# Attention scores computed a second time with the keys in the partitions

### What does this kernel compute?

```python
q = (q_in @ wq + bq).reshape(b, s, H, DH).transpose(0, 2, 1, 3)      # H = 16, DH = 8, s = 128
k = (kv_in @ wk + bk).reshape(b, s, H, DH).transpose(0, 2, 1, 3)
v = (kv_in @ wv + bv).reshape(b, s, H, DH).transpose(0, 2, 1, 3)
scores = jnp.einsum('bhqd,bhkd->bhqk', q, k) / np.sqrt(DH)
if causal:
    scores = jnp.where(mask, scores, -jnp.inf)
attn = jax.nn.softmax(scores, axis=-1)
out = jnp.einsum('bhqk,bhkd->bhqd', attn, v)
out = out.transpose(0, 2, 1, 3).reshape(b, s, d) @ wo + bo
```

### Which lines change?

The scores are still computed with the queries in the partitions, but only for their maxima. The bank of a strip is then written anew with the keys in the partitions: for the self attention first a transposed mask, then per head a matmul with keys and queries exchanged, and then a matmul that adds the negated maximum of each query. For that, the maxima of all strips (padded to 32 columns each) are transposed by one matmul into a bank of the other batch and copied to `negmaxT` by ScalarE; a 0/1 tile `head_pick` picks the head's row and repeats it over the 128 key partitions. One exponential of 128x512 per strip then writes `probT` itself. The probability transposes and their copies are gone. The order within each engine's `attention` changes too. GpSimd builds the transposed mask, `head_pick` and the zero padding in the six layers ahead.

```diff
+GROUPS = ((0, 1, 2, 3),)
...
+    def transposed_mask():
+
+        pool.memset(m.maskT[:, :, :], 0.0).then_inc(s.maskT_set, 1)
+        pool.wait_ge(s.maskT_set, 1)
+        pool.affine_select(out=m.maskT[:, :, :], in_=m.maskT[:, :, :], compare_op=ALU.is_ge, fill=MASKED, base=0,
+                           pattern=[[0, HS], [1, P]], channel_multiplier=-1).then_inc(s.maskT_set, 1)
...
+    def head_columns():
...
+        pool.tensor_tensor(m.head_pick[:, :, :], columns, columns, ALU.mult).then_inc(s.head_pick_set, 1)
...
@@ VectorE, attention(b, t) @@
         score_max(b, t, 0)
+        score_max(b, t, 1)
         if before >= SELF:
             heads_out(other, before)
-        score_max(b, t, 1)
         score_max(b, t, 2)
+        score_max(b, t, 3)
         if before >= SELF:
             block_moments(other, before)
-        score_max(b, t, 3)
-        if before >= SELF:
             block_norm(other, before)
-        probs_out(b, t, 0)
         next_features(other, before)
-        probs_out(b, t, 1)
...
@@ ScalarE @@
     def softmax(b, t, r):
-        act.wait_ge(s.max_done[b], STRIPS * t + r + 1)
-        for j in range(HS):
-            h = HS * r + j
-            last = act.activation(m.prob[b][:, h, :], m.banks[b][:, r, P * j:P * j + P], ACT.Exp, bias=m.negmax[b][:, h:h + 1])
-        last.then_inc(s.exp_done[b], 1)
+
+        act.wait_ge(s.Z_done[b], STRIPS * t + r + 1)
+        act.activation(m.probT[b][:, HS * r:HS * r + HS, :], m.banks[b][:, r, :].rearrange("p (j n) -> p j n", j=HS), ACT.Exp)\
+           .then_inc(s.exp_done[b], 1)
+
+    def negmax_out(b, t, g):
...
+        act.wait_ge(s.NT_done[b], len(GROUPS) * t + g + 1)
+        act.activation(m.negmaxT[b][rows, :], tile(1 - b, 3)[rows, :], ACT.Copy).then_inc(s.negmaxT_ready[b], 1)
...
@@ ScalarE, attention(b, t) @@
         if before >= SELF:
             weighted(other, before)
+            heads(other, before)
+        negmax_out(b, t, 0)
+        if before < CROSS:
+            queries(other, before + 1)
         softmax(b, t, 0)
-        if before >= SELF:
-            heads(other, before)
         softmax(b, t, 1)
         softmax(b, t, 2)
         softmax(b, t, 3)
-        probs_out(b, t, 2)
-        if before < CROSS:
-            queries(other, before + 1)
         if before == CROSS:
             relu(other, 0)
-        probs_out(b, t, 3)
...
@@ TensorE @@
-    def probs(b, t, r):
+    def transposed_base(b, t, r):
+
+        if t == SELF:
+            pe.wait_ge(s.max_done[b], STRIPS * t + r + 1)
+            pe.wait_ge(s.maskT_set, 2)
+            pe.matmul(m.banks[b][:, r, :], m.ident_bf[:, :], m.maskT[:, :, :], start=True, stop=False, skip_group_check=True)
+
+    def transposed_scores(b, t, g):
+
+        pe.wait_ge(s.max_done[b], STRIPS * t + GROUPS[g][-1] + 1)
+        for j in range(HS):
+            for r in GROUPS[g]:
+                rows = slice(STRIP * r, STRIP * r + STRIP)
+                pe.matmul(m.banks[b][:, r, P * j:P * j + P], m.kT_heads[t][b][rows, j, :], m.qT[b][rows, :], start=t == CROSS and j == 0, stop=False,
+                          skip_group_check=True)
+
+    def transposed_negmax(b, t, g):
...
+        pe.matmul(tile(1 - b, 3)[rows, :], m.negmax[b][:, GROUPS[g][0]:GROUPS[g][-1] + 1, :].rearrange("p r c -> p (r c)"), m.ident[:, :],
+                  start=True, stop=True).then_inc(s.NT_done[b], 1)
+
+    def shifted_scores(b, t, g):
...
+        pe.wait_ge(s.negmaxT_ready[b], len(GROUPS) * t + g + 1)
+        for j in range(HS):
+            for r in GROUPS[g]:
+                rows = slice(STRIP * r, STRIP * r + STRIP)
+                last = pe.matmul(m.banks[b][:, r, P * j:P * j + P], m.head_pick[rows, j, :], m.negmaxT[b][rows, :], start=False, stop=True,
+                                 skip_group_check=True)
+                if j == HS - 1:
+                    last.then_inc(s.Z_done[b], 1)
...
@@ TensorE, attention(b, t) @@
         if before < SELF:
-            keep_warm(1, 3, 4)
-            keep_warm(1, 3, 4)
-            keep_warm(1, 3, 4)
+            keep_warm(1, 2, 4)
+            keep_warm(1, 2, 4)
+            keep_warm(1, 2, 1)
         if before >= SELF:
             weighted_back(other, before)
+        transposed_base(b, t, 0)
+        transposed_base(b, t, 1)
+        if before >= SELF:
             heads_back(other, before)
             attention_residual(other, before)
             attention_out(other, before)
-        probs(b, t, 0)
-        probs(b, t, 1)
+        transposed_base(b, t, 2)
+        transposed_negmax(b, t, 0)
+        transposed_base(b, t, 3)
+        transposed_scores(b, t, 0)
         next_features(other, before)
-        probs(b, t, 2)
+        shifted_scores(b, t, 0)
         next_projections(other, before)
-        probs(b, t, 3)
+        if before < CROSS:
+            score_bases(other, before + 1)
+            scores(other, before + 1)
         weighted(b, t, 0)
         weighted(b, t, 1)
         weighted(b, t, 2)
-        if before < CROSS:
-            score_bases(other, before + 1)
         weighted(b, t, 3)
-        if before < CROSS:
-            scores(other, before + 1)
```

More of the change, by code:

```diff
@@ L49 @@
 C_HEAD = C_BT + 2
-NCOLS = C_HEAD + HS
+C_PICK = C_HEAD + HS
+NCOLS = C_PICK + HS
 class Names:
@@ L131, in allocate @@
     m.v = [two(f"v{t}", [P, H, VW]) for t in (SELF, CROSS)]
-    m.negmax = two("negmax", [P, H])
-    m.prob = two("prob", [P, H, P])
+    m.negmax = two("negmax", [P, STRIPS, STRIP])
+    m.negmaxT = two("negmaxT", [P, P])
+    m.head_pick = sb("head_pick", [P, HS, P])
+    m.maskT = sb("maskT", [P, HS, P], BF16)
     m.probT = two("probT", [P, H, P])
@@ L168, in semaphores @@
         "w_att_in w1_in w2_in stored")
-    (s.ident_set, s.ident_bf_set, s.mask_set, s.half_set, s.ones_set, s.eps_set, s.bq_scaled_set, s.shift_set) = single(
-        "ident_set ident_bf_set mask_set half_set ones_set eps_set bq_scaled_set shift_set")
+    (s.ident_set, s.ident_bf_set, s.mask_set, s.half_set, s.ones_set, s.eps_set, s.bq_scaled_set, s.shift_set, s.head_pick_set, s.maskT_set, s.negmax_set) = single(
+        "ident_set ident_bf_set mask_set half_set ones_set eps_set bq_scaled_set shift_set head_pick_set maskT_set negmax_set")
     (s.w_center, s.w_outc_set, s.b_moments, s.b_outc_set, s.pick_set, s.fill_set, s.warm_done, s.std_done) = single(
@@ L189, in semaphores @@
         "F_done x1_ready base_ready aT_done xT_ready aQ_done qT_ready S_done")
-    (s.max_done, s.exp_done, s.PT_done, s.probT_ready, s.PV_done, s.o_recip_ready, s.o_ready, s.OT_done) = by_batch(
-        "max_done exp_done PT_done probT_ready PV_done o_recip_ready o_ready OT_done")
+    (s.max_done, s.exp_done, s.NT_done, s.negmaxT_ready, s.Z_done, s.PV_done, s.o_recip_ready, s.o_ready, s.OT_done) = by_batch(
+        "max_done exp_done NT_done negmaxT_ready Z_done PV_done o_recip_ready o_ready OT_done")
     (s.oT_ready, s.O_done, s.moments, s.rstd2_done, s.normed) = by_batch(
@@ L194, in semaphores @@
     (s.scaled_base, s.H_done, s.relu_done, s.D_done, s.late_ready, s.scaled_ready,
-     s.weightedT_ready, s.WT_done, s.probT_last_ready) = by_batch(
-        "scaled_base H_done relu_done D_done late_ready scaled_ready weightedT_ready WT_done probT_last_ready")
+     s.weightedT_ready, s.WT_done) = by_batch(
+        "scaled_base H_done relu_done D_done late_ready scaled_ready weightedT_ready WT_done")
     return s
@@ L262, in gpsimd_program @@
     pool.wait_ge(s.half_set, 1)
+    def transposed_mask():
[3 more added lines that the diff above has]
+                           pattern=[[0, HS], [1, P]], channel_multiplier=-1).then_inc(s.maskT_set, 1)
+        for b in range(B):
+            pool.memset(m.negmax[b][:, :, :], 0.0).then_inc(s.negmax_set, 1)
+    def head_columns():
+        columns = spread(m.col[:, C_PICK:C_PICK + HS], P)
+        pool.wait_ge(s.own_in, 16)
+        pool.tensor_tensor(m.head_pick[:, :, :], columns, columns, ALU.mult).then_inc(s.head_pick_set, 1)
     def power(b, l):
@@ L319, in gpsimd_program @@
                 context_values(b)
+        if k == 1:
+            transposed_mask()
+        if k == 6:
+            head_columns()
         if k == 4:
@@ L506, in score_max @@
         dve.wait_ge(s.S_done[b], STRIPS * t + r + 1)
-        dve.tensor_reduce(m.negmax[b][:, HS * r:HS * r + HS], m.banks[b][:, r, :].rearrange("p (j n) -> p j n", j=HS),
+        dve.tensor_reduce(m.negmax[b][:, r, 0:HS], m.banks[b][:, r, :].rearrange("p (j n) -> p j n", j=HS),
                           AX.X, ALU.max, negate=True).then_inc(s.max_done[b], 1)
[L510 to L513, removed]
+    def negmax_out(b, t, g):
+        rows = slice(STRIP * GROUPS[g][0], STRIP * GROUPS[g][-1] + STRIP)
+        dve.wait_ge(s.NT_done[b], len(GROUPS) * t + g + 1)
+        dve.tensor_copy(m.negmaxT[b][rows, :], tile(1 - b, 3)[rows, :]).then_inc(s.negmaxT_ready[b], 1)
     def heads_out(b, t):
@@ L592, in vector_program @@
     project_values(0)
+    dve.wait_ge(s.negmax_set, B)
```

(18 more changed lines are left out.)

### Where does the old version spend its time?

The page is one execution under the profiler, slowest core; times in us unless marked ns, Lnnn a source line. Parts: engine busy times, 40 slices in busy tenths (PEclk is TensorE's granted clock), DMA queues, the critical chain, the costliest instruction groups (busy, mean ns, idle before and its releaser), DMA issues.

```text
span 105.8 us, 1976 instructions; the slowest of 8 cores (104.6 to 105.8 us)
## 1 busy us (share of the span) xinstructions
PE 84.5 (80%) x651; PEld 62.1 (59%) x651; DVE 60.7 (57%) x213; ACT 61.3 (58%) x217; POOL 33.4 (32%) x89
## 2 busy tenths in 40 slices
PE   5986988988889888896797976887795789798820
PEld 3765875667757666574276534635544569497710
DVE  1065666676666765765196358538728905527672
ACT  3215557676576654753079549939949983454510
POOL 7773343420235324642500002301300501642510
PEclk9999999999999999999999999999999999999997
DMA  1988898000000000000000000000000000000001
GB/s 17 252 246 289 282 258 280 28 3 3 0 0 0 0 0 0 0 6 0 0 0 0 6 0 0 3 0 3 6 0 0 0 0 6 0 0 0 0 0 50
DMA packets 1606, 4.60 MB, mean 43 GB/s; under 512 B 182, under 2 KB 700, under 8 KB 1468
## 3 DMA queue, kind: packets, MB, share of 16 engines
q1 hardware_dynamic: 1440, 4.21, 13.7%
q10 hardware_dynamic: 156, 0.27, 1.1%
HBM read 4.34 MB, written 0.13 MB: 42 GB/s over the span
## 4 chain that ended last, share of the span: by engine, by line
PE 48%; DVE 23%; ACT 14%; issue 5%; DMA 4%; POOL 4%; DVEq 0%; POOLq 0%
PE psum L798 16%; PE psum L795 7%; ACT prob L719 6%; ACT ek L628 5%; PE psum L842 5%; DVE hT L416 4%; PE psum L948 4%; PE psum L967 4%; DMA own<-in_own 4%; DVE nkmax L421 3%; POOL rstd L337 3%; DVE negmax L507 3%; PE psum L1011 3%; DVE stats L492 2%; PE psum L954 2%
## 5 line engine op out<-in xcount | busy, mean ns | idle before, releaser
L719 ACT ACTIVATE prob<-psum,negmax 128x128 f32<-128x128 f32 x64 | 17.4, 423 | 9.0 <-DVE negmax L507 9.0
L507 DVE TENSOR_REDUCE negmax<-psum 128x4 f32<-128x512 f32 x16 | 10.3, 676 | 10.4 <-PE psum L948 10.4
L337 POOL TENSOR_TENSOR rstd<-mv,minus_half 128x1 f32<-128x1 f32 x9 | 5.0, 552 | 34.1 <-DVE mv L494 34.1
L267 POOL TENSOR_TENSOR rstd<-var,minus_half 128x1 f32<-128x1 f32 x12 | 6.6, 550 | 23.0 <-DVE var L392 23.0
L803 PE MATMUL psum<-fill 128*128 128x256 bf16 x77 | 11.9, 310 | 1.2 <-DVE fill L374 1.2
L628 ACT ACTIVATE ek<-psum,nkmax 128x128 f32<-128x128 f32 x12 | 4.4, 368 | 12.7 <-DVE nkmax L421 12.7
L954 PE MATMUL psum<-ident,prob 128*128 128x128 f32 x64 | 9.9, 278 | 1.1 <-ACT prob L719 0.7
L803 PEld LDWEIGHTS psum<-fill 128*128 128x128 bf16 x77 | 8.5, 112 | 3.7 <-DVE fill L374 1.2
L954 PEld LDWEIGHTS psum<-ident,prob 128*128 128x128 f32 x64 | 7.2, 141 | 2.5 <-ACT prob L719 2.5
L416 DVE TENSOR_SCALAR hT<-psum,own 128x128 f32<-128x128 f32 x12 | 4.9, 409 | 5.6 <-PE psum L795 5.6
L798 PE MATMUL psum<-w_layer,hT 128*128 128x128 f32 x24 | 5.9, 326 | 2.7 <-DVE hT L416 2.7
(11 more groups left out here) (130 smaller groups left out, 196.7 us busy)
## 6 DMA issues: line engine op xcount, KB each, us to landing
w_layer<-in_w_layer SPq DMA_DIRECT2D x1, 1024.0 KB, 8.9
w<-in_w SPq DMA_DIRECT2D x2, 512.0 KB, 15.1
row<-in_rows SPq DMA_DIRECT2D x1, 896.0 KB, 13.6
w_att<-in_w_att SPq DMA_DIRECT2D x1, 512.0 KB, 11.1
w_layer<-in_w_layer ACTq DMA_DIRECT2D x1, 256.0 KB, 4.6
w_layer<-in_w_layer SPq DMA_DIRECT2D x1, 256.0 KB, 6.0
own<-in_own SPq DMA_DIRECT2D x1, 144.0 KB, 4.3
context<-in_context SPq DMA_DIRECT2D x1, 128.0 KB, 9.6
```

The costliest lines, as they stand in the source:

```text
L267: pool.tensor_tensor(m.rstd[b][:, :], m.var[b][:, 1:2], m.minus_half[:, :], ALU.pow).then_inc(s.rstd_done[b], 1)
L337: pool.tensor_tensor(m.rstd2[b][:, :], m.mv[b][:, 1:2], m.minus_half[:, :], ALU.pow).then_inc(s.rstd2_done[b], 1)
L507: dve.tensor_reduce(m.negmax[b][:, HS * r:HS * r + HS], m.banks[b][:, r, :].rearrange("p (j n) -> p j n", j=HS), AX.X, ALU.max, negate=Tru ...
L719: last = act.activation(m.prob[b][:, h, :], m.banks[b][:, r, P * j:P * j + P], ACT.Exp, bias=m.negmax[b][:, h:h + 1])
```

### How fast was the old version?

| what | value |
|---|---|
| time, median of 2 runs | 109.06 us |
| the profiled execution's own time | 107.62 us |
| its span on the slowest core (core 4) | 105.8 us (all cores 104.6 to 105.8) |
| PE busy | 84.5 us, 80% |
| PE weight loads busy | 62.1 us, 59% |
| VectorE (DVE) busy | 60.7 us, 57% |
| ScalarE (ACT) busy | 61.3 us, 58% |
| GpSimd (POOL) busy | 33.4 us, 32% |
| granted TensorE clock, mean | 0.993 |
| chain that ended last, by engine | PE 48%, DVE 23%, ACT 14%, issue 5%, DMA 4%, POOL 4% |

### Faster or slower?

Slower: a run takes 9.1% more time than it did.

The changed kernel took 118.16 us (median of 2 runs, 117.87 and 118.44) against 109.06 us: a ratio of 1.091, 95% interval 1.083 to 1.100. Ratios leave out runs in which one die was disturbed, so some rest on two or three runs.

The account below looks back on a forecast made before the run. The prediction took a chain alternating between the two batches, not a busy engine, to bound the kernel where the change acts. Losses of 1.7 us per middle period, about 3 in the first and 2.9 in the last summed to 7.6: 116.7 us (113.5 to 120.0).

Parts of the forecast that it names:

- its 7.6 us: Whole kernel: the sum of the predicted losses in the first, middle and last periods of the attentions, giving 116.7 us.
- The exponentials leave the shadow of the norm and stand in series behind it: Attentions, ScalarE: the other batch's query scaling goes ahead of the exponentials, 2.4 us for four in a middle period.
- A middle period of 10.1 us, 1.7 more: Middle attentions, one batch's scaled queries to the other's: 10.1 us against 8.41, including 0.8 of unhidden shifting matmuls.
- About 3 more in the first period: First period: added matmuls delay the second batch's queries and its scores precede the first batch's weighting, about 3 us more.
- 2.9 more in the last: Last attention, queries to copy: 12.9 us instead of 10.0, from shift end near 9.3, exponentials 2.4 and ReLUs 1.1.
- Nothing in the layers: Layers ahead of the attentions: the prediction gave no term for them or for GpSimd's mask.
- The two sets of 32 small matmuls at about 1.27 us each: Each attention, TensorE: the added matmuls take about 1.27 us per set, judged by the weighting's 32.

### Why the prediction came close to the time, and where it was wrong

It said 116.7 us (113.5 to 120.0), and the time was 118.16. The direction held, and so did its main reason, that the attentions' chain gets longer. But that the sum came out is luck, as two errors cancel: all of its 7.6 us were put down to the attentions, which lost 4.3 us, and nothing to the layers ahead, which lost 0.95 us on a core with a full clock and 6.8 us on the slowest.

The main cause of the measured outcome has two parts.

- *The attentions' chain, 39.0 us instead of 34.7 on every core whose clock held.* With the mask moved out of the way and TensorE's idle times filled, every core kept its clock, and the kernel was still 5.1% slower (4.3 to 5.8); about 1 us of that lies outside this stage, and its cause is open. Leaving out the 32 matmuls of each attention that add the negated maxima (the shift) shortened this stage by 3.0 us; they stand ahead of the query projection, and in the last attention ahead of the exponentials. Halving the exponentials took 0.86 us from the last attention alone. The two savings need not add. The 1.35 us that remain without the shift, 0.81 of them in the last attention, were not taken apart.
- *GpSimd's mask, built in the layers at a step with no room for it.* It delays one norm, TensorE waits 0.71 us, and on five of eight cores the granted clock fell to half right after. The mask alone made the kernel before 3.4% slower, with its attentions unchanged. Building it four half steps later (two layers) took the loss from 9.1 to 5.9%. Eight fill matmuls in TensorE's two idle times kept the clock up with the mask where it was, and took the loss to 6.2% (5.0 to 7.4). Of the layers' loss they left only the delay of 0.95 us: so the clock, not the delay, is the larger part.

The steps of the prediction, one by one:

- *The exponentials leave the shadow of the norm and stand in series behind it.* Wrong for the first three attentions. They do start behind the queries, but beside the other batch's scores and the weighting on TensorE, which take as long. With half of each exponential left out, the periods stayed at 9.62, 9.18 and 9.11 us. The step looked for a new series on ScalarE, and counted only for the first period that TensorE now does the other batch's scores first, which makes the weighting wait in every one. It held in the last attention, where no queries follow and the halving took 0.86 us.
- *A middle period of 10.1 us, 1.7 more.* 9.12 us, 0.7 more. Four exponentials took 2.05 us, not 2.4, as each began before the one ahead had ended (0.60 us each, one every 0.48); and from the normalised output to the queries it was 5.2 us, not 4.9 and 0.8 more. That the projection waits for the shifting matmuls was right, but they are worth 0.47 us of this period (9.11 against 8.64 without them).
- *About 3 more in the first period.* From the first scores to the end of the first cross queries it was 18.70 us instead of 16.27: 2.4 more.
- *2.9 more in the last.* 11.2 us from the queries to the last copy instead of 10.0: 1.2 more. The shift ended 8.3 us after the queries, not near 9.3, a term that no row shows; the exponentials took 2.06 us, not 2.4. The terms as written, 9.3, 2.4 and 1.1, also add up to 12.8 and not 12.9.
- *Nothing in the layers.* The prediction had no term for the mask, although the change put 1.6 us of GpSimd work ahead of a norm that used to start 0.5 us after GpSimd's last fill. This is the step that failed outright.
- *The two sets of 32 small matmuls at about 1.27 us each.* 1.17 us each at full clock, so right to 0.1 us.

### What carries over to other kernels?

Freed work is worth nothing by itself: ScalarE gave up 12.7 us and the kernel lost 9.1 us, since it waits on a chain that alternates between batches, into which the change put TensorE work. Set-up work on an engine that looks idle has to be checked against that engine's next deadline, not against its share of the span; the same 1.6 us cost the kernel before 3.4% at one step, and the layers of the changed kernel nothing measurable four half steps later (46.7 to 47.1 us, as before). And where TensorE is kept at full clock by steady work, a new wait is priced twice: once for itself, and once for the clock it may lose.

### What had not been expected of the hardware

An idle time of 0.71 us and one of 0.27 us soon after were followed by a half clock on five cores, for some 20 us on the worst of them, while three with the same instructions and the same waits stayed at full speed; which core was hit worst changed between the two executions (core 3, then core 6, each with a mean clock of 0.904). On that worst core the layers took 53.5 us instead of 47.7. TensorE's recorded busy time was 4.92 of every 5 us at the half clock, so a high busy share can be a slow engine, and the clock row has to be read first. The Trainium skill, in "TensorE: Matmul & The Clock Gate", Part 1: The HAM clock gate, says that "the default state is throttled, and activity releases the throttle"; the fills agree, as with them no core was below full speed at these places. The 20 us at the half clock agree less well, as TensorE was recorded as busy for 4.92 of every 5 us in them.

Taking TensorE work out did not save the clock: without the shifting matmuls the attentions were 3.0 us shorter on six cores, but two lost the clock within them and took 38.4 and 39.5 us instead of 36.05. With the mask late and these matmuls in place, three cores lost it, for 1.4 us each (40.4 instead of 39.0). Why the loss was larger without them was not tried.
